# One ScalarE pass over all 512 columns in the convolution of a projection, with the first two columns corrected by VectorE

**Profile.** One profiled execution on the slowest core, in us unless ns is written; L12 is line 12 of the kernel. 1 busy time (PEld: TensorE's weight loads), 2 busy tenths in 40 slices (PEclk: granted clock), 3 DMA queues, 4 the chain that ended last, 5 costly groups with the idle time before them and its releaser, 6 DMA issues.

```text
span 1133.5 us, 18043 instructions
## 1 busy us (share of the span) xinstructions
PE 1042.8 (92%) x6378; PEld 839.7 (74%) x6378; DVE 794.9 (70%) x1455; ACT 463.3 (41%) x995; POOL 631.5 (56%) x677
## 2 busy tenths in 40 slices
PE   5896759999999999999999999999999999978996
PEld 3565647787887888788887888788887878867774
DVE  5666646687776878677787868677787878685443
ACT  3355524344444343444444444434444444423242
POOL 0147656557474657557475667557474657575211
PEclk9797979999999999999999999999999999999998
DMA  5245330222122221222222221222121221312332
GB/s 163 61 159 170 127 121 19 66 85 75 57 75 85 65 69 44 84 85 75 56 76 89 67 69 38 84 85 75 56 76 51 67 71 38 94 47 94 109 86 84
DMA packets 52215, 90.58 MB, mean 80 GB/s; under 512 B 6362, under 2 KB 11098, under 8 KB 52126
## 3 DMA queue, kind: packets, MB, share of 16 engines
q1 hardware_dynamic: 49072, 85.25, 24.8%
q10 hardware_dynamic: 3054, 4.18, 1.1%
HBM read 78.14 MB, written 11.27 MB: 79 GB/s over the span
## 4 chain that ended last, share of the span: by engine, by line
PE 73%; DVE 12%; ACT 5%; issue 5%; POOL 2%; DMA 2%; ACTq 0%; POOLq 0%; DVEq 0%
PE gate_up L884 10%; PE gate_up L885 10%; PE bank L756 10%; PE bank L758 10%; PE bank L757 10%; PE down L895 6%; PE down L896 6%; PE bank L847 2%; DVE hid_lo L746 2%; ACT hid L527 2%; DVE tmp L676 2%; PE spectrum L756 1%; PE spectrum L758 1%; PE spectrum L757 1%; PE bank L869 1%
## 5 line engine op out<-in xcount | busy, mean ns | idle before, releaser
L557 POOL TENSOR_TENSOR acc<-acc,tmp 128x256 f32<-128x256 f32 x160 | 124.3, 777 | 131.9 <-DVE tmp L676 121.2
L676 DVE TENSOR_TENSOR tmp<-spectrum,filt 128x512 f32<-128x512 f32 x256 | 173.1, 680 | 0.0
L756 PE MATMUL bank<-xT_hi,win_hi 128*128 128x512 f32 x384 | 162.9, 424 | 10.2 <-DVE cv L652 5.3
L884 PE MATMUL gate_up<-x2T_hi,wg_sb 128*128 128x256 f16 x704 | 167.4, 278 | 0.0
L885 PE MATMUL gate_up<-x2T_lo,wg_sb 128*128 128x256 f16 x704 | 165.4, 275 | 0.0
L884 PE MATMUL gate_up<-x2T_hi,wu_sb 128*128 128x256 f16 x704 | 163.7, 273 | 0.0
L885 PE MATMUL gate_up<-x2T_lo,wu_sb 128*128 128x256 f16 x704 | 163.5, 273 | 0.0
L895 PE MATMUL down<-wd_sb,hid_hi 128*128 128x512 f32 x352 | 148.9, 423 | 10.0 <-DVE hid_lo L746 5.3
L758 PE MATMUL bank<-xT_hi,win_lo 128*128 128x512 f32 x384 | 155.9, 406 | 0.0
L757 PE MATMUL bank<-xT_lo,win_hi 128*128 128x512 f32 x384 | 155.6, 405 | 0.0
L740 DVE SCALAR_TENSOR_TENSOR hid<-gate_up,up_scale,hid 128x256 f32<-128x256 f32 x176 | 84.5, 480 | 89.4 <-ACT hid L527 88.8
(11 more groups left out here) (110 smaller groups left out, 2161.1 us busy)
## 6 DMA issues: line engine op xcount, KB each, us to landing
wd_sb<-wd_scratch SPq DMA_DIRECT2D x176, 256.0 KB, 2.6
xstage<-in_x SPq DMA_DIRECT2D x32, 256.0 KB, 4.4
x<-in_x SPq DMA_DIRECT2D x32, 256.0 KB, 2.8
out<-x SPq DMA_DIRECT2D x32, 256.0 KB, 3.2
x<-in_win SPq DMA_DIRECT2D x12, 256.0 KB, 3.0
x2T_lo<-in_wd SPq DMA_DIRECT2D x6, 256.0 KB, 2.8
wd_scratch<-x2T_lo ACTq DMA_DIRECT2D x6, 256.0 KB, 2.1
x<-in_wd SPq DMA_DIRECT2D x5, 256.0 KB, 2.8
```

The source lines that it names most:

```text
L557: G.tensor_tensor(acc[:, i, 0, :], acc[:, i, 0, :], t[:, 1, :], ALU.subtract)
L676: TT(dst, spectrum[j % 2][:, :, :], k_part, ALU.mult).then_inc(made_done, 1)
L756: mm(out_ap, ah, bh, start=k == 0, stop=False)
L884: mm(dst, w[:, kb, rows(q)], x2T_hi[:, kb, ts], start=kb == 0, stop=False)
```

**Timings so far.**

| | before |
|---|---|
| device time, median of 3 runs | 1137.11 us |
| the profiled execution's own time | 1135.29 us |
| its span | 1133.5 us |
| granted TensorE clock, mean | 0.969 |
| PE busy | 1042.8 us (92%) |
| VectorE busy | 794.9 us (70%) |
| GpSimd busy | 631.5 us (56%) |
| ScalarE busy | 463.3 us (41%) |

**Task.**

```python
u = x @ in_proj_w.T + in_proj_b
u = jnp.transpose(u, (0, 2, 1))
uc = jax.lax.conv_general_dilated(u, short_w, window_strides=(1,), padding=[(2, 2)],
                                  feature_group_count=3 * D, ...)
uc = uc[..., :L] + short_b[None, :, None]
x0, x1, v = jnp.split(uc, 3, axis=1)
v = v * x1
v = _fftconv(v, k, filter_bias)
y = v * x0
...
x = _layernorm(x + out_proj(y))
x = _layernorm(x + down(silu(gate(x)) * up(x)))
```

**Modification.** ScalarE makes one pass over columns 0 to 511 with the bias of the later tokens. VectorE then adds to the first two columns, in SBUF, minus the constant that they have too much, and goes on with taps 1 and 0 as before. The correction passes a semaphore of its own. The constants are computed once, ahead of the steps, in 7 small VectorE operations (6 before); rows 0 and 1 of `conv_bias` now hold the corrections, row 2 the full bias. The first "conv" on ScalarE waits for them.

```diff
@@ scalar, step "conv"
-                    for a, b in ((0, 1), (1, 2), (2, L)):
-                        last = A(dst[:, a:b], bank[k % 2][:, a:b], ACT.Identity, scale=taps[:, q, 2:3],
-                                 bias=conv_bias[:, min(a, 2), q:q + 1])
-                    last.then_inc(tap2_done, 1)
+                    if n == 0 and c == 0:
+                        act.wait_ge(bias_step, 7)
+                    A(dst, bank[k % 2][:, :], ACT.Identity, scale=taps[:, q, 2:3],
+                      bias=conv_bias[:, 2, q:q + 1]).then_inc(tap2_done, 1)
@@ vector, ahead of the steps
-            done = 0
-            for row, tap, base in ((0, 2, in_out_bias[:, 1, :]), (1, 1, conv_bias[:, 0, :]), (2, 0, conv_bias[:, 1, :])):
-                TT(conv_bias[:, row, :], in_out_bias[:, 0, :], taps[:, :, tap], ALU.mult).then_inc(bias_step, 1)
-                dve.wait_ge(bias_step, done + 1)
-                TT(conv_bias[:, row, :], conv_bias[:, row, :], base, ALU.add).then_inc(bias_step, 1)
-                dve.wait_ge(bias_step, done + 2)
-                done += 2
+            b, low, both, full = in_out_bias[:, 0, :], conv_bias[:, 1, :], conv_bias[:, 0, :], conv_bias[:, 2, :]
+            TT(low, b, taps[:, :, 0], ALU.mult).then_inc(bias_step, 1)
+            TT(both, b, taps[:, :, 1], ALU.mult).then_inc(bias_step, 1)
+            TT(full, b, taps[:, :, 2], ALU.mult).then_inc(bias_step, 1)
+            dve.wait_ge(bias_step, 3)
+            TT(both, both, low, ALU.add).then_inc(bias_step, 1)
+            TT(full, full, in_out_bias[:, 1, :], ALU.add).then_inc(bias_step, 1)
+            dve.wait_ge(bias_step, 5)
+            TT(full, full, both, ALU.add).then_inc(bias_step, 1)
+            dve.wait_ge(bias_step, 6)
+            TS(conv_bias[:, :2, :], conv_bias[:, :2, :], -1.0, None, ALU.mult).then_inc(bias_step, 1)
+            dve.wait_ge(bias_step, 7)
@@ vector, step "conv"
                     dve.wait_ge(tap2_done, number + 1)
+                    TT(dst[:, :2], dst[:, :2], conv_bias[:, :2, q], ALU.add).then_inc(ends_done, 1)
+                    dve.wait_ge(ends_done, number + 1)
                     STT(out=dst[:, 1:], in0=src[:, :L - 1], scalar=taps[:, q, 1:2], in1=dst[:, 1:],
                         op0=ALU.mult, op1=ALU.add).then_inc(tap1_done, 1)
```

More of the change, by code:

```diff
@@ L265, in build @@
         x_hi_done = sem("x_hi_done")
-        tap2_done, tap1_done, v1_done = sem("tap2_done"), sem("tap1_done"), sem("v1_done")
+        ends_done, tap2_done, tap1_done, v1_done = (sem(n) for n in ("ends_done", "tap2_done", "tap1_done", "v1_done"))
         v_hi_done, acc_hi_done, acc_lo_done = sem("v_hi_done"), sem("acc_hi_done"), sem("acc_lo_done")
```

**Predicted.** TensorE bounds the steady part, ScalarE then VectorE the fill before about 130 us. Gains of 3.1 us and at most 1.7 us (partly the same steps), against 1 to 2 us lost: about 3 us below 1135.3, so 1133 us, within 1127 to 1139.

**Effect.** The kernel now needs 0.7% more time.

| | before | after |
|---|---|---|
| device time, median of 6 runs each | 1137.47 us | 1144.07 us |
| ratio of after to before | | 1.007, 95% interval 1.0046 to 1.0095 |
| the profiled execution's own time | 1135.29 us | 1142.58 us |
| its span | 1133.5 us | 1140.8 us |
| granted TensorE clock, mean | 0.969 | 0.968 |

The kernel became slower by 0.7%, and the interval lies clear of 1, where 3 us less was forecast. The ratio is taken from fast runs alone, without the slow one of 1208.8 us, and is not the quotient of the two medians (1.0058).

What follows compares the result with a forecast made beforehand.

Steps and rivals of the forecast that it cites:

- The steady part is bound by TensorE: In the steady part TensorE was taken as the bound, busy for over 90% of nearly every slice.
- six waits for a bank: Steady part: TensorE's waits on VectorE's last convolution pass, 10.0 us in six times; shortening them gives at most 1.7 us.
- ScalarE's pass: Each conv step on ScalarE: three activations lasting 1.27 us become one near 774 ns, some 0.48 us less.
- The small VectorE operation: Added to each conv step on VectorE: a tiny operation and a wait on its own result, about 0.2 us with the handover.
- The 170 ns: Duration of the nearest existing VectorE operation, on SBUF operands and also waited for, used to price the added one.
- A step on the chain: A conv step on the chain of waits was to get about 0.28 us shorter.
- the added VectorE work: 96 x 0.2 = 19 us more on VectorE in all, of which 1 to 2 us was to reach TensorE.
- The rival in the forecast: Operation costs VectorE 0.5 us in all 96 steps, delaying feed-forward steps: about 24 us more, 1160 us; slower by over 2%: 0.02.
- Eleven steps on the chain: Conv steps visible among the chain's longest pieces, 8 before 130 us: 11 x 0.28 = 3.1 us gained.

**Why the prediction was wrong.**

The kernel went from 1137.47 to 1144.07 us (ratio 1.007, interval 1.0046 to 1.0095); the forecast was 1133 us, and a range of 1127 to 1139 us. The main cause is one VectorE operation in six: the addition to the first two columns reads two SBUF tensors, and in the second step of stream v it was held for 1.22 us behind a running GpSimd operation, in 12 of the 16 halves. Each time VectorE's later work came late, and TensorE waited 0.40 to 0.44 us for a bank ahead of the output projection. With only the 16 operations of that step, of the 96, rewritten to read PSUM the kernel took 1131.19 us (ratio 0.9953), with only the other 80 rewritten 1138.42 us (1.0031).

- **The steady part is bound by TensorE, and "conv" reaches it as six waits for a bank.** TensorE was busy as said, but the six waits, from the list of its matmuls, were not all. In each of the 12 steady halves the first weight load of the output projection also sat idle for 0.31 to 0.36 us until VectorE's last pass ended. So there was no room behind that pass: in the stretch at 457 us, 0.48 us of its delay came through in full.
- **ScalarE's pass falls from 1.27 to 0.78 us.** Right: the single pass over 512 columns takes 778 ns, 0.49 us less.
- **The small VectorE operation costs 0.2 us with its handover.** This is the step that failed. The 170 ns were taken from a 128x12 operation at about 9 us, before the pipeline started, with GpSimd idle. Among GpSimd's work the added operation took 0.43 us on average, 58 of 96 stretched, each to the end of a GpSimd operation, and 1.22 us in the place that counts. Rewritten to read one tensor from PSUM, all 96 took 202 to 222 ns and the kernel 1130.3 us (ratio 0.9942).
- **A step on the chain gets 0.28 us shorter.** Where GpSimd is idle this held: the time from ScalarE's start to VectorE's tap-1 pass fell from 1.30 to 1.01 us in the fill (at 47 us). In the second step of stream v it rose from 2.03 to 3.16 us in the steady part.
- **Of the added VectorE work 1 to 2 us reaches the end.** Too little: 5.2 us came in net over the stretch with the 12 waits, 0.43 us a wait, even after what ScalarE's shorter pass gave there. The rival in the forecast (an operation of 0.5 us that delays the feed-forward steps behind it) had the direction and nearly the mean, but charged all 96 steps alike; the 16 operations of one step were worth more than the other 80.
- **Eleven steps on the chain give 3.1 us.** The benefit was mis-sized as well: with the correction left out the kernel took 1127.04 us, 9.2 us below the 1136.23 us of before, 4.7 us of it in the fill. Two errors of opposite effect, 9.2 us of gain taken as 3.1 to 4.8 and a loss of about 17 us (ratio 1.007 against 0.992) taken as 1 to 2, made the sum; the first hid a part of the second.

The rows that would have told stood in the trace of the kernel before (ns: least, median, largest). The nearest one in size is the norm's `shift`, also two columns and all its inputs in SBUF. It took 152 to 161 ns in 19 of its 32 times and 1234 to 1243 ns in the other 13, each of which ended 0.01 to 0.02 us after a GpSimd operation:

```profile
L723 DVE SCALAR_TENSOR_TENSOR shift<-moments,rstd x32: 152/155/1243, 162.7 to 1129.2; 128x2 f32<-128x2 f32 x32
```

Two other operations of VectorE have the same shape, one from a bank and one with both inputs in SBUF:

```profile
L688 DVE TENSOR_TENSOR cx<-bank,cx x64: 424/425/426, 77.2 to 1051.5; 128x256 f32<-128x256 f32 x64
```
```profile
L690 DVE TENSOR_TENSOR cx<-cx,y_low x64: 424/425/1003, 77.6 to 1051.9; 128x256 f32<-128x256 f32 x64
```

The medians are equal, the largest is 426 ns for the one and 1003 ns for the other. And 128x256 `hid_lo`, also with both inputs in SBUF, ran from 412 to 1519 ns:

```profile
L746 DVE TENSOR_TENSOR hid_lo<-hid,hid_hi x176: 412/426/1519, 179.2 to 1122.3; 128x256 fp32r<-128x256 f32 x176
```

By the rule of the Trainium skill (page "SBUF — State Buffer", section "Who interferes with whom") a VectorE instruction with at most one SBUF input, outside the 2-port modes, doesn't contend with GpSimd. The trace agrees: 96 of 96 corrections from PSUM within 202 to 222 ns.

**What to carry to other kernels.**

Before a small VectorE operation is added beside a busy GpSimd (here 55% of the span), take its price from the largest and mean durations of operations with the same kinds of inputs in the same stretch, not from a quiet one; where one tensor input can come from PSUM, write it so (here 0.9942 instead of 1.007 of the time before). A fixed order of steps turns one held operation into a delay for all behind it: look at which of them frees a buffer with no slack, and read the waits of TensorE's weight loads beside those of its matmuls, and compare the end of the producer with the start of the reader. Where the time between them is the same as in a place with an open wait (0.05 us here), there is no slack.

**What the runs showed of the hardware that was not expected.**

The length of a held small operation is set by the other engine's: 2 columns took 1.22 us, the rest of a GpSimd operation of 1.45 us over 512 columns that had begun 0.24 us earlier. The held corrections all end 0.01 to 0.02 us after the other engine's operation.

The two jumps of 1.5 us between the kernels come with the granted clock, around the transposes of x at the turn from one sequence to the next. Windows of the kernel before, and then of the changed one (us; busy us and instructions of PE, PEld, DVE, ACT and POOL; granted clock, DMA share, GB/s):

```profile
480.00:485.00 5.00, 3.62 (x27) 2.93 (x28) 3.49 (x6) 3.36 (x8) 1.28 (x1) 1.00 0.04 7
485.00:490.00 5.00, 5.00 (x42) 4.45 (x41) 3.57 (x7) 1.87 (x4) 0.61 (x1) 1.00 0.83 272
```
```profile
480.00:485.00 5.00, 2.82 (x20) 2.27 (x19) 2.33 (x6) 3.88 (x9) 1.27 (x1) 0.89 0.20 54
485.00:490.00 5.00, 5.00 (x33) 3.96 (x32) 1.68 (x4) 1.54 (x4) 0.00 (x0) 0.77 0.35 123
483.90:487.30 3.40, 3.40 (x13) 2.46 (x13) 2.20 (x4) 1.43 (x4) 1.02 (x1) 0.50 0.00 0
```

TensorE has a wait of 2.2 us there in both kernels, the longest of its waits for the transposes; after it the clock stayed at 2.4 GHz in the one and was at 1.2 GHz for 3.4 us in the other (0.50 from 483.9 us). The same wait of 2.2 us stands at six turns in both. The low clock follows it at two of them in the kernel before (at 354 and 736 us) and at four in the changed one (at 354, 484, 614 and 743 us); the two that only the changed kernel has are the two jumps. Other kernels have it at other turns, and the kernel before has one more at 1003 us that the changed one hasn't (clock 0.96 against 1.00 from 1000 to 1133 us), which is where the changed kernel got 1.6 us back. So of the 7.3 us between the two profiled executions the clock accounts for about 1.5 us, two jumps less the one given back. Between runs of one kernel the mean clock moved as well: from 0.964 to 0.977 in the five runs with the PSUM form throughout, whose times went from 1133.98 to 1126.12 us. Whether the change makes such a fall more likely was not tried and stays open. It adds to the distances between the kernels, but the waits that tell the 16 operations from the other 80 are in the traces.
